# Moving one PSUM copy behind two mask passes in VectorE's order of the first attention

## The diff under test

In VectorE's list for a group, the copy of pass 4G-1 stood between the second and the third shift. It now stands behind all four shifts and behind `scale_out(G - 2)`. No instruction is added or taken away, and no other engine's list changes.

```diff
@@ -918,11 +918,8 @@
                 dve.wait_ge(s["gated"], 1)
                 for G in range(GROUPS0 + DRAIN0):
                     g, b = G % 16, G // 16
-                    shift(4 * G)
-                    shift(4 * G + 1)
-                    copy_turned(4 * G - 1)
-                    shift(4 * G + 2)
-                    shift(4 * G + 3)
+                    for i in range(4):
+                        shift(4 * G + i)
                     if G == 0:
                         evict(("V", 0, 2))
                         evict(("V", 0, 3))
@@ -932,6 +929,7 @@
                         ffn["shift_bits"](dve, step, GU_PIECES)
                         ffn["mask_bits"](dve, step, GU_PIECES)
                     scale_out(G - 2)
+                    copy_turned(4 * G - 1)
                     early_piece(G)
                     copy_turned(4 * G + 1)
                     for job in late_jobs(G - 1):
```

## The program it belongs to

```python
def _L0_xattn_ref(x, cond, mask, wq, bq, wk, bk, wv, bv, wo, bo):
    inv_sqrt_d = np.float32(1.0 / np.sqrt(D))
    q = _w8a8_linear(x, wq, bq).reshape(B, N, H, D).transpose(0, 2, 1, 3)
    k = (cond @ wk.T + bk).reshape(B, L, H, D).transpose(0, 2, 1, 3)
    v = (cond @ wv.T + bv).reshape(B, L, H, D).transpose(0, 2, 1, 3)
    scores = jnp.einsum('bhnd,bhld->bhnl', q, k) * inv_sqrt_d + mask[:, None]
    attn = jax.nn.softmax(scores, axis=-1)
    o = jnp.einsum('bhnl,bhld->bhnd', attn, v)
    o = o.transpose(0, 2, 1, 3).reshape(B, N, C)
    return _w8a8_linear(o, wo, bo)

x = x + jnp.tanh(g_xattn[0]) * _L0_xattn_ref(_layernorm(x), ctx_2048, mask, ...)   # the stage of the change
x = x + jnp.tanh(g_ffn[0]) * _L0_ffn_ref(...)                                      # 4-bit weights
x = x + jnp.tanh(g_xattn[1]) * _L1_xattn_ref(...)
x = x + jnp.tanh(g_ffn[1]) * _L1_ffn_ref(...)                                      # 64 experts
```

## Where the time went without the edit

| | us |
|---|---|
| median of 3 executions | 2677.65 (2676.59 to 2684.66) |
| the profiled execution's own time | 2677.65 |
| span of its profile | 2675.9 |
| the 64 groups of the first attention, in the trace | about 45 to 470 |
| 160 to 240 us: PE, DVE, ACT busy | 77.19, 60.34, 62.75 of 80 |
| 240 to 320 us | 76.54, 59.98, 64.58 of 80 |
| 320 to 400 us | 73.45, 67.95, 56.79 of 80 |
| 400 to 480 us | 58.49, 67.16, 50.65 of 80 |

### Its profile

One profiled execution on the slowest core, in us unless ns is written; L12 is line 12 of the kernel. 1 busy time (PEld: TensorE's weight loads), 2 busy tenths in 40 slices (PEclk: granted clock), 3 DMA queues, 4 the chain that ended last, 5 costly groups with the idle time before them and its releaser, 6 DMA issues. The chain is left out here.

```text
span 2675.9 us, 45585 instructions
## 1 busy us (share of the span) xinstructions
PE 2460.2 (92%) x15601; PEld 1960.3 (73%) x15628; DVE 1720.9 (64%) x3753; ACT 1383.9 (52%) x3511; POOL 1038.2 (39%) x993
## 2 busy tenths in 40 slices
PE   7999988699996999998999999999999996399994
PEld 5667664477775888886899999899999986255552
DVE  7868788687776666665766666666666665523221
ACT  4777777466664444444655555555555553022221
POOL 4444321466664555454322222222222221155553
PEclk9999999799998999999999999999999998699997
DMA  4110121300105555557512422331151137799997
GB/s 142 53 49 25 42 74 43 89 1 32 56 32 172 171 196 181 191 191 247 162 48 75 155 76 68 116 103 40 56 158 52 45 102 210 232 309 298 297 295 155
DMA packets 221287, 337.01 MB, mean 126 GB/s; under 512 B 23939, under 2 KB 105219, under 8 KB 220547
## 3 DMA queue, kind: packets, MB, share of 16 engines
q1 hardware_dynamic: 203747, 290.70, 34.2%
q0 software_dynamic: 14912, 39.85, 6.5%
q10 hardware_dynamic: 2400, 3.55, 0.4%
HBM read 227.70 MB, written 110.53 MB: 126 GB/s over the span
## 5 line engine op out<-in xcount | busy, mean ns | idle before, releaser
L2178 POOL TENSOR_SCALAR a_prob<-a_prob,a_rinv 128x640 f32<-128x640 f32 (+3 forms) x256 | 252.4, 986 | 702.6 <-DVE a_rinv L2332 702.6
L2322 DVE CUSTOM_DVE_ANT_0 a_prob<-a_s_ps,a_future,a_rs 128x640 f32<-128x640 f32 (+3 forms) x256 | 277.5, 1084 | 225.5 <-PE a_s_ps L139 217.8
L2202 ACT ACTIVATE a_probT<-a_t_ps 128x512 fp32r<-128x512 f32 (+3 forms) x512 | 237.3, 516 | 333.4 <-PE a_t_ps L2252 333.4
L2338 DVE TENSOR_TENSOR a_probT<-a_t_ps,a_probT 128x512 fp32r<-128x512 f32 (+3 forms) x512 | 277.3, 583 | 66.3 <-ACT a_probT L2202 63.7
L2193 ACT ACTIVATE a_prob<-a_prob,a_nb 128x640 f32<-128x640 f32 (+3 forms) x256 | 252.9, 988 | 8.9 <-DVE a_nb L2322 8.9
L137 PE MATMUL a_o_ps<-a_probT,a_v 128*128 128x256 f32 x832 | 245.6, 295 | 0.0
L139 PE MATMUL a_o_ps<-a_probT,a_v 128*128 128x256 f32 x832 | 233.0, 280 | 0.0
L138 PE MATMUL a_o_ps<-a_probT,a_v 128*128 128x256 f32 x832 | 232.3, 279 | 0.0
L2252 PE MATMUL a_t_ps<-kept_ident,a_prob 128*128 128x128 f32 x1664 | 225.4, 274 | 2.4 <-POOL a_prob L2178 2.0
L2252 PEld LDWEIGHTS a_t_ps<-kept_ident,a_prob 128*128 128x128 f32 x1664 | 194.3, 141 | 24.9 <-POOL a_prob L2178 2.6
L137 PE MATMUL a_s_ps<-h_split 128*128 128x512 f32 (+3 forms) x512 | 180.6, 353 | 9.8 <-PEq L105 5.7
(11 more groups left out here) (308 smaller groups left out, 6560.4 us busy)
## 6 DMA issues: line engine op xcount, KB each, us to landing
expert_ring<-in_w_gate SPq DMA_DIRECT2D x64, 384.0 KB, 18.3
expert_ring<-in_w_up SPq DMA_DIRECT2D x64, 384.0 KB, 19.6
expert_ring<-in_w_down SPq DMA_DIRECT2D x64, 384.0 KB, 23.2
l_q_hi<-p_turned SPq DMA_DIRECT2D x64, 256.0 KB, 2.4
l_q_lo<-p_turned SPq DMA_DIRECT2D x64, 256.0 KB, 2.1
h_split<-l_q_hi SPq DMA_DIRECT2D x62, 256.0 KB, 3.2
h_split<-l_q_lo SPq DMA_DIRECT2D x62, 256.0 KB, 3.8
l_v_hi<-p_vs SPq DMA_DIRECT2D x32, 256.0 KB, 2.3
```

The lines of the kernel that those rows point to most:

```text
L2178: pool.tensor_scalar(prob[:, k % 4, 0:w], prob[:, k % 4, 0:w], rinv[:, k % 4:k % 4 + 1], 1.0, ALU.mult, ALU.mult).then_inc(s["weighted"], 1)
L2202: act.activation(probT[0][:, pair % 2, i * 4:i * 4 + n, k % 2], t_ps[i][:, 0:n * P].rearrange("p (m n) -> p m n", n=P), ACT.Copy).then_inc ...
L2322: dve.tensor_tensor_reduce(prob[:, k % 4, 0:w], s_ps[:, k % 2, 0:w], future[:, M1 - w:M1], rs[:, u, h:h + 1], 3.0e38, ALU.add, ALU.min, nb ...
L2338: dve.tensor_tensor(probT[1][:, pair % 2, i * 4:i * 4 + n, k % 2], t_ps[i][:, 0:n * P].rearrange("p (m n) -> p m n", n=P), probT[0][:, pai ...
```

## A guess before measuring

The prediction took TensorE's own list to mostly set the pace where the change acts. Its terms, 8 - 3 - 3 = +2 us, gave 2680 us, with a range of 2668 to 2693.

## On the chip

Slower: a run takes 0.61% more time than it did.

| | before | after |
|---|---|---|
| median | 2682.39 us (8 executions, 2676.59 to 2686.33) | 2697.77 us (8 executions, 2692.19 to 2705.16) |
| ratio | | 1.0061 (95% interval 1.0046 to 1.0076) |
| span of the profiled execution | 2675.9 us | 2692.2 us |
| first shift of group 0 to last shift of group 63 | 45.0 to 464.9 us | 45.3 to 483.0 us |

The account below looks back on a forecast made before the run.

Parts of the forecast that it names:

- groups in which TensorE leads: Most groups: VectorE's 0.94 us wait before its copy is filled with two shifts and scale_out; change about nothing.
- groups in which VectorE is late: No idle time before the copy, which ends later; up to 1.0 us each in perhaps 10 of 16, plus 8 us.
- the loss runs through the scores: In late groups the second turn starts near 67.9 instead of 66.8, the scores near 68.4 instead of 67.4.
- 3 us come back because the scores no longer wait for the shifts: About 6 us of TensorE's waits for the shifts go, some in the same late groups; 3 us counted as gain.
- 3 us more come back in the last quarter: Last quarter of the stage: the idle time VectorE fills makes it late less often, 3 us gained.
- +8, -3 and -3: Late groups cost 8 us; 3 us return from waits for the shifts, 3 us from VectorE being late less often.

## Afterwards

### Why the prediction was wrong

The forecast was 2680 us (2668 to 2693), 2 us above the kernel before; measured were 2697.8, and a ratio that is worth 16.4 us.

The main cause of the 16.4 us: in the groups in which VectorE was busy without a gap, the new order puts its two copies next to each other. The second copies what TensorE turns into the bank that the first frees, so VectorE stands idle for one trip to TensorE and back, 0.81 us (0.12 hand-over, 0.66 for the turn of one pass, 0.03 back). Before, the third and fourth mask pass and the division by the row sums lay between the copies and hid it. With the new order in just 13 of the 64 groups the kernel took 12.3 us more (7.8 to 16.9); with it in all groups but those, 5.6 us more (2.1 to 9.4).

- **That groups in which TensorE leads change by nothing.** Right. In groups where VectorE had waited for TensorE, its idle time moved from the first copy to the second, and the distance between groups stayed the same to 0.01 us in most of them (5.75 us before and after in one of them). With the new order everywhere but in the 13 groups, the 29 others before the weight unpacking grew by 0.0 us together.
- **That groups in which VectorE is late lose up to 1.0 us each, in perhaps ten of them, 8 us.** Near in size for one group, a little small in sum, and with the wrong path. With the new order in the 13 groups alone, these lose 10.6 us by the trace, eleven of them 0.65 to 1.3 us each. The size of one came out near by another path, so it doesn't confirm the mechanism. The prediction counted the groups from TensorE's waits for the shifts (the mask passes); those to count are the ones in which VectorE had next to no idle time.
- **That the loss runs through the scores, which come late behind the turn.** Wrong as the main path. The scores did start about 1.0 us later, as forecast (1.05 us in one group). But with TensorE's scores put ahead of that turn, a typical one of these groups took 5.73 us, as with the scores late, against 4.89 before; six more of the 13 kept their length to 0.01 us, and only three got shorter than the late scores had left them at full clock, by 1.1 us together. (That kernel was 19.8 us slower than before, 12.1 to 27.6, but it pays 10.3 us elsewhere for its own order.) Filling VectorE's gap helped instead: with the division by the row sums moved behind the first copy, 0.41 us of the 0.81 were hidden, that group took 5.32 us, and the kernel was 3.5 us over before (-0.8 to 7.8).
- **That 3 us come back because the scores no longer wait for the shifts.** This step failed. The waits did go (6.1 us in 16 groups, none after), but in those groups VectorE was the busy engine, so TensorE's wait had cost nothing, and its wait for the copy came instead (9.5 us in 14 groups).
- **That 3 us more come back in the last quarter, where VectorE gets ahead.** This step failed in the net. Five groups there, at full clock before and after, do get shorter, by 2.5 us together, where a wait was filled; five others at full clock get longer by 2.4 us. In the net the last part of the stage, from group 42 of 64 on, grew by 4.4 us in the trace of the change, and by 2.6 us with the new order everywhere but in the 13 groups. That growth stands in groups with a lower clock in one of the traces. One of these groups has nothing between its copies, as the 13 do, and was 1.06 us longer at full clock in a third trace. How the rest splits between the trip, late scores and the clock isn't settled.
- **The clock, which the prediction left out.** In the profiled execution of the change, groups 2, 10 and 34 fell into stretches of a lower granted clock (0.74, 0.84 and 0.89) and were about 4 us longer than with the same order in another trace, where it was 0.82, 1.00 and 1.00. This explains scatter more than the change: over its executions, the changed kernel had a mean granted clock of 0.960 to 0.965, and took 2705.29 us at the lower end and 2691.55 us at the upper. The mean was 0.9625 over 17 executions, against 0.9638 over 19 of the kernel before, a difference of 0.0013; even if TensorE set the pace everywhere, that would be 3.5 us of 2690 by my estimate. Whether the new order brought this difference about isn't shown.

The terms of the forecast were +8, -3 and -3. Measured in the traces they were +10.6, 0 and +2.6 to +4.4 (the last with an unknown share of the clock), which is 13 to 15 us of the 16.4. The two credits that weren't there matter more than the term that was too small.

### What to carry to other kernels

Before moving an instruction of an engine, look at what lies between it and the next one that depends on it through another engine: those instructions may be hiding a round trip, and a trip that nothing hides costs its full length where that engine has no idle time. Count such places by the idle time of the engine whose list is changed, group by group (at most 0.91 us in each of the 13 groups that lost, and at least 1.41 in 27 of the 29 others before the unpacking), and not by the waits of its partner; sums over the stage (VectorE's waits for the turn were 68.2 us before and 64.1 after) can stay equal while free waits turn into paid ones. A wait of the other engine that goes away is a gain only where that engine sets the pace.

### What the runs showed of the hardware

A trip from VectorE over TensorE and back took 0.81 us in group after group: the weight load starts 0.12 us after the end of the copy that frees the bank, four 128x128 transposes of f32 take 0.66 us to their end, and the next copy starts 0.03 us later. Two copies of VectorE with nothing between them start 1.49 us apart by it, where an independent instruction starts 0.60 us after the copy, so the trip costs 0.89 us.

The granted clock fell in the middle of a stage in which TensorE was hardly idle. Stretches of 5 us of the changed kernel (busy time of each engine with its instructions, then the granted clock, the share of the DMA engines and GB/s):

```profile
275.00:280.00 5.00, 3.62 (x53) 2.53 (x53) 3.51 (x11) 3.69 (x10) 2.61 (x3) 1.00 0.00 0
280.00:285.00 5.00, 4.88 (x64) 3.31 (x65) 3.18 (x10) 4.47 (x12) 2.39 (x2) 1.00 0.15 56
285.00:290.00 5.00, 3.50 (x22) 1.43 (x20) 2.81 (x11) 4.96 (x11) 2.50 (x2) 0.83 0.00 0
290.00:295.00 5.00, 5.00 (x53) 3.67 (x54) 3.50 (x12) 2.61 (x8) 2.56 (x3) 0.83 0.01 3
```

TensorE was busy 3.62 and 4.88 of 5 us ahead of the stretch with the fall, and its longest pauses there and in that stretch were 1.45 us. A mean of 0.83 over 10 us is a part of it at 1.2 GHz and the rest at 2.4; the scores, 1.14 us otherwise, took 1.90 there, and the group 7.38 us instead of 5.95. About the same groups in the kernel with the new order in 13 groups, with 3.51 of 5 us busy twice in a row, stayed at 1.00:

```profile
275.00:280.00 5.00, 3.51 (x44) 2.18 (x48) 3.54 (x11) 4.96 (x12) 3.74 (x3) 1.00 0.15 56
280.00:285.00 5.00, 3.51 (x49) 2.37 (x37) 3.00 (x10) 4.47 (x13) 2.50 (x2) 1.00 0.00 0
```

The Trainium skill (TensorE: Matmul & The Clock Gate, section "What's actually happening") says that the clock has two states, 1.2 and 2.4 GHz, and that TensorE's recent activity decides between them. The rows agree with the two states; that nearly equal activity ended in a fall in one trace and not in the other shows that a single trace can't tell what the clock costs a kernel.
